# State-space scan on four states at a time, with TensorE filling the other pair of PSUM banks

## What was changed

The two states of a step become four. VectorE multiplies two banks of `pb` in one instruction (1024 elements for each partition) and scans them in the next one; the scan now comes right after its own product, and no product is issued ahead. The four banks form two pairs; the semaphore `scanned`, one count a scan, takes the place of `b_free`, and TensorE waits for it once for each pair of banks. `b_done` counts pairs of banks, too. The ready-made products now take the upper four states of a chunk (a whole pair of banks) in the groups `q` = 1 and 3: 8 pairs of banks a unit in place of 12 single ones. ScalarE makes them with 16 activations of a unit in place of 12, at chunks 1, 2, 8 and 10.

```diff
         SUB = 4 * NCH
-        TM = 3
-        TURNED = (1, 2, 3)
+        PAIRS = SUB // 2
+        TURNED = (1, 3)
...
-        def turned(p):
-            return p % 4 == TM and p // 4 // DJ in TURNED
-
-        def made(p):
-            return sum(not turned(i) for i in range(p + 1))
+        def turned(r):
+            return r % 2 == 1 and r // 2 // DJ in TURNED
+
+        def made(r):
+            return sum(not turned(i) for i in range(r + 1))
...
                 def body(u, v, d, before, after):
-                    scanned, summed = Turn(u, SUB, 4), Turn(u, NCH, 2)
+                    scanned, summed = Turn(u, PAIRS), Turn(u, NCH, 2)
                     for n in range(NCH):
...
                             part_ = slice(4 * half, 4 * half + 4)
-                            pool.wait_ge(s["b_free"], scanned(4 * n + 2 * half + 2))
+                            pool.wait_ge(s["scanned"], scanned(2 * n + half + 1))
                             if half == 0:
...
-                    q, j = p // 4 // DJ, p // 4 % DJ
+                    q, j, i = p // 4 // DJ, p // 4 % DJ, p % 2
                     if j == 0:
-                        pe.wait_ge(s["tp_in"], Turn(u, len(TURNED))(TURNED.index(q) + 1))
-                    pe.wait_ge(s["b_free"], Turn(u, SUB, 4)(p - 3))
+                        pe.wait_ge(s["tp_in"], Turn(u, 2 * len(TURNED))(2 * TURNED.index(q) + i + 1))
                     for o in range(2):
                         for h in range(2):
-                            ins = nc.tensor.transpose(pb[:, p % 4, o, h * P:h * P + P], tp[:, TURNED.index(q) % 2, o, h, j * P:j * P + P], k.ident[:])
-                    ins.then_inc(s["b_done"], 1)
+                            ins = nc.tensor.transpose(pb[:, p % 4, o, h * P:h * P + P], tp[:, i, o, h, j * P:j * P + P], k.ident[:])
+                    if i:
+                        ins.then_inc(s["b_done"], 1)
...
-                    if turned(p):
+                    r = p // 2
+                    if p % 2 == 0 and (r >= 2 or not (isinstance(u, int) and u == 0)):
+                        pe.wait_ge(s["scanned"], Turn(u, PAIRS)(r - 1))
+                    if turned(r):
                         turn_products(u, v, p)
...
                         pe.wait_ge(s["stacked"], u + 1)
-                    pe.wait_ge(s["b_free"], Turn(u, SUB, 4)(p - 3))
                     for o in range(2):
...
                         ins = nc.tensor.matmul(pb[:, p % 4, o, :], one_state(st), bst2[:, v, 0:L], start=True, stop=True)
-                    ins.then_inc(s["b_done"], 1)
+                    if p % 2:
+                        ins.then_inc(s["b_done"], 1)
...
                     if free is not None:
-                        act.wait_ge(s["b_free"], free)
+                        act.wait_ge(s["scanned"], free)
                     for o in range(2):
...
-                def products(u, v, q, o, free):
-
-                    if o == 0:
+                def products(u, v, q, i, free):
+
+                    if i == 0:
                         act.wait_ge(s["last_out"], u + 1)
...
                             act.wait_ge(s["b_done"], free)
-                    st = q * NQ_ + 2 * TM + o
-                    for h in range(2):
-                        ins = nc.scalar.activation(tp[:, TURNED.index(q) % 2, o, h, :], dtut[:, h, :], ACT.Copy, scale=bt[:, v, h, st:st + 1])
-                    if o:
-                        ins.then_inc(s["tp_in"], 1)
+                    for o in range(2):
+                        st = q * NQ_ + 4 + 2 * i + o
+                        for h in range(2):
+                            ins = nc.scalar.activation(tp[:, i, o, h, :], dtut[:, h, :], ACT.Copy, scale=bt[:, v, h, st:st + 1])
+                    ins.then_inc(s["tp_in"], 1)
...
                         for m in range(4):
-                            free = Turn(u, SUB, 4)(4 * (n - 1) + m + 1) if n or before is not None else None
+                            free = Turn(u, PAIRS)(2 * (n - 1) + m // 2 + 1) if n or before is not None else None
                             if n + 1 < NCH:
...
                             take_steps(u)
-                        if n == 1:
-                            for o in range(2):
-                                products(u, v, 1, o, Turn(u, SUB)(0) if before is not None else None)
-                        if n in (5, 7):
-                            products(u, v, 2, n // 2 - 2, Turn(u, SUB)(0) if before is not None else None)
-                        if n in (9, 10):
-                            products(u, v, 3, n - 9, Turn(u, SUB)(32))
+                        if n in (1, 2):
+                            products(u, v, 1, n - 1, Turn(u, PAIRS)(0) if before is not None else None)
+                        if n in (8, 10):
+                            products(u, v, 3, n // 2 - 4, Turn(u, PAIRS)(PAIRS // 2))
                         if after is not None:
...
-                dve.sem_inc(s["b_free"], 4)
                 dve.sem_inc(s["y_free"], 2)
...
-                def product(u, v, p):
-
-                    j = p // 4 % DJ
-                    if p < 4 * DJ and p % 4 == 0:
+                def product(u, v, r):
+
+                    j, at = r // 2 % DJ, 2 * (r % 2)
+                    if r < 2 * DJ and r % 2 == 0:
                         dve.wait_ge(s["dt_set"], Turn(u, DJ)(j + 1))
-                    b2 = pb[:, p % 4]
-                    dve.wait_ge(s["b_done"], Turn(u, SUB)(p + 1))
-                    nc.vector.tensor_tensor(b2, b2, dtu2[:, v, j:j + 1, 0:L].broadcast_to([P, 2, L]), ALU.mult).then_inc(s["b_set"], 1)
+                    dve.wait_ge(s["b_done"], Turn(u, PAIRS)(r + 1))
+                    b4 = pb[:, at:at + 2].rearrange("p g s t -> p (g s) t")
+                    nc.vector.tensor_tensor(b4, b4, dtu2[:, v, j:j + 1, 0:L].broadcast_to([P, 4, L]), ALU.mult).then_inc(s["b_set"], 1)
+
+                def scan(u, r):
+
+                    n, half = r // 2, r % 2
+                    if half == 0:
+                        dve.wait_ge(s["hc_done"], Turn(u, 2 * NCH, 16)(2 * n - 2))
+                    dve.wait_ge(s["da_done"], Turn(u, SUB)(2 * r + 2))
+                    if turned(r):
+                        dve.wait_ge(s["b_done"], Turn(u, PAIRS)(r + 1))
+                    else:
+                        dve.wait_ge(s["b_set"], Turn(u, made(PAIRS - 1))(made(r)))
+                    steps = pb[:, 2 * half:2 * half + 2].rearrange("p g s t -> p (g s t)")
+                    four = lambda ap: ap[:, n % 2, 4 * half:4 * half + 4, :].rearrange("p s t -> p (s t)")
+                    nc.vector.tensor_tensor_scan(four(hs), four(da), steps, 0.0, ALU.mult, ALU.add).then_inc(s["scanned"], 1)
...
                 def body(u, v, d, before, after):
-                    for n in range(NCH):
-                        for m in range(4):
-                            p = 4 * n + m
-                            if p + 1 < SUB:
-                                if not turned(p + 1):
-                                    product(u, v, p + 1)
-                            elif after is not None:
-                                product(u + 1, 1 - v, 0)
-                            if m == 0:
-                                dve.wait_ge(s["hc_done"], Turn(u, 2 * NCH, 16)(2 * n - 2))
-                            dve.wait_ge(s["da_done"], Turn(u, SUB)(p + 1))
-                            if turned(p):
-                                dve.wait_ge(s["b_done"], Turn(u, SUB)(p + 1))
-                            else:
-                                dve.wait_ge(s["b_set"], Turn(u, made(SUB - 1))(made(p)))
-                            two = lambda ap: ap.rearrange("p s t -> p (s t)")
-                            nc.vector.tensor_tensor_scan(two(hs[:, n % 2, 2 * m:2 * m + 2, :]), two(da[:, n % 2, 2 * m:2 * m + 2, :]), two(pb[:, p % 4]), 0.0, ALU.mult, ALU.add).then_inc(s["b_free"], 1)
+                    for r in range(PAIRS):
+                        n = r // 2
+                        if not turned(r):
+                            product(u, v, r)
+                        scan(u, r)
+                        for m in (2 * (r % 2), 2 * (r % 2) + 1):
                             if before is not None:
...
-                product(0, 0, 0)
                 units(dve, body)
```

More of the change, by code:

```diff
@@ L1824, in section_mamba @@
         names = ("w_first w_in w_ready eye_set rates in_back out_back proj_done proj_free lead uc_done xd_done xd_out part_set part_cut stacked last_bc last_out rate_l decay_l sum_l y_last z_last dt_done "
-                 "dt_free dt_exp dt_set crow_in c_out c_even c_odd dtut_done dtut_in tp_in b_done b_free da_done b_set hc_done y_free ys_done o_done o_out "
+                 "dt_free dt_exp dt_set crow_in c_out c_even c_odd dtut_done dtut_in tp_in b_done scanned da_done b_set hc_done y_free ys_done o_done o_out "
                  "sqd var std scaled normed f_done f_out conv_link soft_link soft_low soft_top last_link act_head act_tail").split()
```

## What the kernel has to compute

```python
def _mamba(x, Win, convw, convb, Wx, Wdt, bdt, Alog, Dp, Wout):
    ...
    uc = _silu(uc)                       # causal convolution over 4 tokens
    x_dbl = jnp.einsum('bld,ed->ble', uc, Wx)
    dt = softplus(... @ Wdt + bdt)
    Bv, Cv = x_dbl[..., 16:48], x_dbl[..., 48:]
    A = -jnp.exp(Alog)
    def step(h, ins):
        dt_t, B_t, C_t, u_t = ins
        dA = jnp.exp(dt_t[..., None] * A)
        h = dA * h + (dt_t * u_t)[..., None] * B_t[:, None, :]
        y = jnp.einsum('bdn,bn->bd', h, C_t)
        return (h, y)
    ...
    y = ys.transpose(1, 0, 2) + uc * Dp
    y = y * _silu(z)
    return jnp.einsum('bld,ed->ble', y, Wout)
```

## The kernel as it stood

| | before |
|---|---|
| median of three runs | 3731.81 us |
| profiled execution, its time | 3738.08 us |
| its span | 3736.3 us |
| mean granted TensorE clock | 0.941 of full speed |
| busy in the whole span: PE, DVE, ACT, POOL | 3177.2, 2509.6, 2060.3, 1907.3 us |
| busy from 1400 to 2900 us: PE, DVE, ACT, POOL | 1302.32, 1398.62, 1126.93, 1327.68 us |
| granted clock from 1400 to 2900 us | 0.99 |
| L2127, TensorE's sums of states, whole span | 4096 matmuls, 1069.2 us busy |
| L2326, ScalarE's decays, whole span | 2048 activations, 863.8 us busy |
| L2348, ScalarE's ready-made products, whole span | 192 activations, 125.2 us busy |

### One profiled run, no edit

One profiled execution on the slowest core, in us unless ns is written; L12 is line 12 of the kernel. 1 busy time (PEld: TensorE's weight loads), 2 busy tenths in 40 slices (PEclk: granted clock), 3 DMA queues, 4 the chain that ended last, 5 costly groups with the idle time before them and its releaser, 6 DMA issues. The chain is left out here.

```text
span 3736.3 us, 61028 instructions
## 1 busy us (share of the span) xinstructions
PE 3177.2 (85%) x19916; PEld 2391.4 (64%) x19916; DVE 2509.6 (67%) x3780; ACT 2060.3 (55%) x4490; POOL 1907.3 (51%) x1672
## 2 busy tenths in 40 slices
PE   0959989989986889888888888898888887999957
PEld 0649976668974566666666666666665665666544
DVE  6351126653126999999999999999999833666541
ACT  0232225551226778777777778777777433666522
POOL 0013312200315898898888898988898600000024
PEclk9779989999997999999999999999999997999965
DMA  3039930012951111111111111111111000000036
GB/s 104 1 122 332 334 112 2 2 42 104 331 200 64 35 36 46 36 35 47 35 49 46 35 37 35 47 35 35 36 46 35 23 12 15 2 2 2 1 96 200
DMA packets 134796, 262.22 MB, mean 70 GB/s; under 512 B 13792, under 2 KB 106328, under 8 KB 123960
## 3 DMA queue, kind: packets, MB, share of 16 engines
q1 hardware_dynamic: 124568, 230.99, 18.8%
q0 software_dynamic: 9888, 27.01, 2.2%
HBM read 233.42 MB, written 24.55 MB: 69 GB/s over the span
## 5 line engine op out<-in xcount | busy, mean ns | idle before, releaser
L2013 POOL TENSOR_TENSOR ssm_hc<-ssm_hs,ssm_cb 128x1024 f32<-128x1024 f32 x512 | 1205.3, 2358 | 178.0 <-PE ssm_py L2127 157.9
L2513 DVE TENSOR_TENSOR_SCAN ssm_hs<-ssm_da,ssm_pb 128x512 f32<-128x512 f32 x1024 | 1222.0, 1208 | 96.0 <-POOL ssm_hc L2013 91.3
L2127 PE MATMUL ssm_py<-ssm_hc,ident 128*128 128x256 f32 x4096 | 1069.2, 384 | 39.2 <-POOL ssm_hc L2013 39.2
L2326 ACT ACTIVATE ssm_da<-ssm_dt,ssm_an 128x255 f32<-128x255 f32 x2048 | 863.8, 498 | 194.1 <-DVE ssm_hs L2513 155.5
L2127 PEld LDWEIGHTS ssm_py<-ssm_hc,ident 128*128 128x128 f32 x4096 | 709.8, 192 | 119.4 <-POOL ssm_hc L2013 47.2
L2494 DVE TENSOR_TENSOR ssm_pb<-ssm_pb,ssm_dtu 128x512 f32<-128x512 f32 x832 | 563.7, 678 | 49.1 <-PE ssm_pb L2114 25.6
L2114 PE MATMUL ssm_pb<-ssm_bst,ssm_eyeb 96*128 96x256 bf16 x1664 | 327.9, 279 | 140.3 <-DVE ssm_hs L2513 121.8
L2114 PEld LDWEIGHTS ssm_pb<-ssm_bst,ssm_eyeb 96*128 96x128 bf16 x1664 | 133.1, 99 | 346.2 <-DVE ssm_hs L2513 248.7
L3353 DVE TENSOR_TENSOR moe_hid<-moe_pu,moe_actg 128x512 f32<-128x512 f32 x71 | 49.1, 692 | 349.1 <-PE moe_pu L2988 349.1
L2988 PEld LDWEIGHTS moe_pu<-moe_xt,moe_up 128*128 128x128 f32 x2272 | 266.8, 193 | 6.4 <-ACT moe_xt L3113 3.0
L2988 PE MATMUL moe_pu<-moe_xt,moe_up 128*128 128x128 f32 x2272 | 267.8, 277 | 1.8 <-ACT moe_xt L3113 1.8
(11 more groups left out here) (591 smaller groups left out, 5195.8 us busy)
## 6 DMA issues: line engine op xcount, KB each, us to landing
moe_up<-in_moe_up SPq DMA_DIRECT2D x72, 1024.0 KB, 6.1
ssm_cb<-ssm_c_dram SPq DMA_DIRECT2D x64, 1024.0 KB, 5.6
moe_down<-in_moe_down SPq DMA_DIRECT2D x72, 512.0 KB, 7.1
sw_wt<-in_sw_w SPq DMA_DIRECT2D x64, 192.5 KB
moe_x_dram<-moe_tok SPq DMA_DIRECT2D x32, 128.0 KB
moe_yg<-moe_y_dram SPq DMA_DIRECT2D x16, 256.0 KB, 3.3
tok_w<-in_wd SPq DMA_DIRECT2D x4, 576.0 KB, 12.8
out<-h SPq DMA_DIRECT2D x1, 2056.0 KB, 6.4
```

What stands on the lines that cost most here:

```text
L2013: nc.gpsimd.tensor_tensor(hc[:, n % 2, part_], hs[:, n % 2, part_], cb[:, q % 2, part_, :], ALU.mult).then_inc(s["hc_done"], 1)
L2127: ins = nc.tensor.matmul(sums(j), k.ident[:], hc[:, n % 2, st, :], start=False, stop=(q == QN - 1 and st == NQ_ - 1 and j % 2 == 1))
L2326: ins = nc.scalar.activation(da[:, n % 2, 2 * m + o, 1:L], dt2[:, v, j, 1:L], ACT.Exp, scale=a_n[:, d, j, st:st + 1])
L2513: nc.vector.tensor_tensor_scan(two(hs[:, n % 2, 2 * m:2 * m + 2, :]), two(da[:, n % 2, 2 * m:2 * m + 2, :]), two(pb[:, p % 4]), 0.0, ALU.m ...
```

## A guess before measuring

Three engines nearly in step, VectorE closest to the limit: 5.3 us saved, 4 us hand-over and about 3 us waits added a unit, net plus 1.2, times 16 about 19 us, so 3750 us, range 3695 to 3800.

## Timing with the edit

Change in run time: +1.5%.

The kernel after took 3786.26 us, the median of four runs (3772.63 to 3797.14), beside 3732.16 us for the kernel before, also the median of four. The ratio is 1.015, with a 95% interval of 1.012 to 1.018: 54 us slower. The profiled execution took 3782.66 us, its span 3780.6 us, its mean granted TensorE clock 0.942.

What follows compares the result with a forecast made beforehand.

Steps and rivals of the forecast that it cites:

- Wider instructions save about 3 us a unit: VectorE: 64 scans and 52 products a unit become 32 and 24, each instruction's fixed part about 0.05 us: about 3 us.
- Four more ready-made products save 2.3 us a unit: VectorE: four double products a unit go to TensorE and ScalarE, 4 x 0.58, or 2.3 us saved.
- The hand-over from product to scan costs 0.17 us each, 4 us a unit: VectorE: each product now feeds the next scan, adding 24 x 0.17, or 4 us a unit.
- VectorE's own work falls by 1.3 us a unit: VectorE: about 5.3 us saved less 4 us of hand-overs leaves only some 1.3 us a unit.
- The waits grow by 3 us a unit or a little less, most of it for GpSimd: VectorE's waits: 1 us in each of two or three stretches for GpSimd, about 1 us for refills, each unit.
- the 1.2 us forecast: Whole unit: the net of saved work and added waits, plus 1.2 us, times 16 about 19 us.
- That GpSimd starts later through the sums: TensorE's sums behind the first refill come about 1.1 us later, so GpSimd starts later and VectorE waits in some chunks.
- The strongest way to a faster kernel: Ring slack and old waits absorb the shift: 21 us gained, up to 50 with cheaper hand-over, about 3705 us; faster 0.36.

## Afterwards

### Why the prediction was right in direction, and which step failed

**The main cause.** The kernel became 54 us slower (ratio 1.015, 1.012 to 1.018), and the loss lies in the 16 units of the state-space layer (a unit is one image in one direction). Two losses are shown, and with a third that was not tested they eat up what the wider instructions save.

The larger: a scan of four states frees PSUM banks only in pairs, so TensorE may start its refills only later. With this one wait made coarser in the kernel before, and no instruction changed, the kernel took 3768.06 us beside 3709.22 us, and the stretch from the end of the first unit to the end of the last grew by 43 us. With each bank released by itself in the kernel after, in two versions whose scans are cut in two, the time fell from 3788.89 to 3758.75 us, and the same stretch by 34 us.

The smaller is the hand-over: each scan now waits for the product right ahead of it on VectorE. With the product written elsewhere, so that the scan did not depend on it, the stretch was 32 us shorter than in the kernel after.

By the median time of one unit, 117.0 us less 2.2 us (banks released singly) less 1.9 us (no hand-over) is 112.9 us, near the 113.0 us of before. The two were not undone together, so that they add up is an inference; if they do, nothing is left of what the wider instructions save, so something else must cost time as well. Two candidates are on record: the new set of ready-made products (0.9 us a unit by itself in the kernel before) and ScalarE's late decays (1.8 us of waits a unit), which no run took away.

**Wider instructions save about 3 us a unit: right in size, but not in what it buys.** A scan of 1024 elements was followed after 2.20 us, where two of 512 took 2 x 1.13 us, and a product of 1024 elements ahead of a scan that did not depend on it took 1.12 us against 2 x 0.58 us. This leaves a fixed part of about 0.05 us an instruction. The forecast counted this part of the four products that VectorE gives up twice, in the 3 us and in the 2.3 us below, which is 0.2 us. The Trainium skill's Vector Engine (DVE) Microarchitecture Reference, section "Measured stream behaviour on trn2", gives 1.0417 ns a column and about 75 ns an instruction, measured on 32-bit integers; the trace agrees with the slope, (1.12 - 0.58) us / 512 = 1.05 ns, and shows a smaller fixed part here.

**Four more ready-made products save 2.3 us a unit: they don't.** With the new set of ready-made products alone in the kernel before, a unit took 113.9 us instead of 113.0. VectorE had less to do and waited the more for GpSimd (112.5 us, before 91.3).

**The hand-over from product to scan costs 0.17 us each, 4 us a unit: nearly right.** The scan starts 1.26 us (median) after its product and 1.12 us where it doesn't depend on it: 0.14 us, with 0.2 us in some stretches; why there are two levels is open. The Trainium skill's VectorE: DVE Perf Modes, section "The DRAIN you can't avoid", says of a chain of eight copies that a semaphore after each costs nothing extra. Here a scan that waits for the product right before it starts 0.14 us later than one that doesn't; for this pair of instructions the measurement decides.

**VectorE's own work falls by 1.3 us a unit: right.** 64 x 1.126 + 52 x 0.583 = 102.4 us before, 32 x 2.204 + 24 x 1.26 = 100.8 us after, 1.6 us less (from the start of one instruction to the start of the next, medians).

**The waits grow by 3 us a unit or a little less, most of it for GpSimd: this step failed, in size and in place.** VectorE's waits grew from 91.3 + 25.6 + 4.4 = 121.3 us to 98.7 + 73.0 + 4.6 + 32.8 = 209.1 us, that is 5.5 us a unit: 0.5 us for GpSimd, 3.2 us for TensorE's refills and ready-made banks, 1.8 us for ScalarE's decays, which the forecast had left out altogether. With 1.6 us less of VectorE's own work this is 3.9 us a unit, and the median unit grew by 4.0 us, instead of the 1.2 us forecast; so the kernel lost 54 us and not 18.

The forecast had seen that a pair of banks is refilled only after the scan of four states, but it let this cost time mainly through TensorE's sums and GpSimd (two or three stretches of 1 us a unit) and gave the waits for refills themselves 1 us; they grew by 3.2 us. The release by the pair alone, brought into the kernel before, cost 3.3 us a unit (116.3 against 113.0). TensorE is 85% busy; as I read it, an engine so full doesn't win such lost time back when the projections of the next unit come, but no run shows this reading.

The late decays are another matter. They stayed at 32.7 us where each bank was released by itself, so the release by the pair doesn't make them. Once a unit, VectorE waits 1.9 us for them; with the new set of ready-made products in the kernel before it was 1.0 us. There the scan started 1.00 us after the first of these decays (2032.57 to 2033.57 us of that trace), in the kernel after 1.79 us (2053.30 to 2055.09 us), as it needs the decays of four states and not of two. So, as I read it, about half of this wait comes with the new set and the rest with the wider scan. What it costs in time was not tested.

**That GpSimd starts later through the sums: seen, but not as VectorE's wait.** GpSimd's idle time for TensorE's sums of states rose from 157.9 to 217.7 us, but its busy time stayed (1205.3 us for the product with C), so its idle time had to grow with the layer. Which engine the lateness shows at is a matter of order: in the kernel after with both refills of a pair ahead of the sums, VectorE's waits for refills fell to 16.5 us, those for GpSimd rose to 152.6 us, and a unit still took 117.1 us.

**The strongest way to a faster kernel, that the buffers handed round have slack enough:** they had too little. Banks released later cost 43 us in the kernel before, and banks released earlier won 34 us in the kernel after with its scans cut in two.

### What to carry to other kernels

When two engines pass a ring of buffers, the grain of the release matters and not only the number of buffers: count when the producer may start the next one. Four banks released by the pair and not singly cost 2.2 to 3.3 us of a unit of 113 us here, with a producer that was 85% busy. Wider instructions save only their small fixed part (0.05 us here), and a consumer that stands right behind its producer on the same engine (0.14 us here) can cost more than that; the kernel before kept an independent instruction between them. If idle time only moves to another engine when you reorder work, the engine named at the wait is not the cause; and idle time that grows as the whole gets longer proves nothing by itself.

### What the runs showed that I had not expected

A wait made coarser, with no instruction changed, cost 43 us in the layer, nearly as much as the whole change. Giving 64 of VectorE's products to ScalarE and TensorE made a unit 0.9 us longer. And TensorE's order of refills and sums, which set all of VectorE's waits for refills (73.0 or 16.5 us), had no effect on the time of a unit (117.0 and 117.1 us).
